# Expert rows scatter-added straight into the output with two tiles in flight, and an attention stage without its loop

### What is the reference?

```python
x = x + attention(layernorm(x), ctx, ctx, tau, delta, ...)     # out: (32, 128, 256)
# experts, on xt = layernorm(x) as 4096 rows
logits = xt @ router_w.T                                        # (4096, 8)
topk_vals, topk_idx = top_k(logits, 2)
g = sigmoid(topk_vals); g = g / (g.sum(-1, keepdims=True) + 1e-10)
for e in range(8):
    ge = sum(where(topk_idx == e, g, 0), -1)
    h = silu(xt @ w_gate[e]) * (xt @ w_up[e])                   # hidden width 512
    out = out + ge[:, None] * (h @ w_down[e])
x = x + out
```

### Which lines change?

Attention's finished rows go straight to the output tensor, and the experts' rows are added there too; `sums` and the final copy are gone. Rows that only fill up a tile are dropped by a bounds check on the row number. A scatter-add now waits for the tile two before it; it waits for the tile just before only where the expert changes between them, which the kernel reads for each tile from a small table made by VectorE. The first scatter-add also waits for that table. The attention stage's blocks 1 and 2 are written out.

```diff
-TABLE = 25
+TABLE = 28
...
-    sums = nc.dram_tensor("sums", (TOK + P, D), F32, kind="Internal").ap()
...
-    sums_of_batches = sums[0:TOK, :].rearrange("(b l) d -> l b d", l=L)
+    out_of_batches = out.rearrange("b l d -> l b d")
+    out_by_token = out.rearrange("b l d -> (b l) d")
...
-        def copy_out(eng, first, last):
-
-            for i in range(TPI):
-                eng.wait_ge(y_out[i], 16 * NT // TPI)
-            n = TOK // NOUT
-            for c in range(first, last):
-                eng.dma_start(out_rows_of(out)[c * n:(c + 1) * n, :], sums[c * n:(c + 1) * n, :]).then_inc(stored, 16)
-            eng.wait_ge(stored, 16 * NOUT)
...
-            copy_out(sp, 0, NOUT // 2)
+            for i in range(TPI):
+                sp.wait_ge(y_out[i], 16 * NT // TPI)
...
                     pool.wait_ge(y_ready, it * TPI + t + 1)
-                    if inside(it, TPI, t - 1, NT):
+                    if inside(it, TPI, t - 2, NT):
+                        pool.wait_ge(y_out[(t - 2) % TPI], it * 16 + 16 * ((t - 2) // TPI + 1))
+                    if isinstance(it, int) and it * TPI + t == 0:
+                        pool.wait_ge(x1_stored, 16 * NU)
+                        pool.wait_ge(table_step, TABLE)
+                    elif isinstance(it, int) and it * TPI + t <= TPI:
                         pool.wait_ge(y_out[(t - 1) % TPI], it * 16 + 16 * ((t - 1) // TPI + 1))
                     else:
-                        pool.wait_ge(x1_stored, 16 * NU)
+
+                        others = pool.value_load(others_i[0:1, bass.ds(it * TPI + t - 1, 1)], min_val=16,
+                                                 max_val=16 * NT // TPI)
+                        pool.wait_ge(y_out[(t - 1) % TPI], others)
                     pass_waits(pool)
                     pool.indirect_dma_start(
-                        sums[:, :], bass.IndirectOffsetOnAxis(ap=META[:, t % TPI, 1:2].bitcast(U32), axis=0),
-                        YS[:, t % TPI, :], None, compute_op=ALU.add).then_inc(y_out[t % TPI], 16)
+                        out_by_token, bass.IndirectOffsetOnAxis(ap=META[:, t % TPI, 1:2].bitcast(U32), axis=0),
+                        YS[:, t % TPI, :], None, bounds_check=TOK - 1, oob_is_err=False, compute_op=ALU.add
+                        ).then_inc(y_out[t % TPI], 16)
...
-            copy_out(act, NOUT // 2, NOUT)
...
         def attention_blocks(eng, step):
 
-            for it, first, end in ((-1, SPI // 2, SPI), (0, 0, SPI)):
-                for loc in range(first, end):
-                    step(it, loc)
-            with eng.Fori(1, NIT - 1) as it:
-                for loc in range(SPI):
-                    step(it, loc)
-            for it, first, end in ((NIT - 1, 0, SPI), (NIT, 0, SPI // 2 + 8)):
+            blocks = [(-1, SPI // 2, SPI)] + [(it, 0, SPI) for it in range(NIT)] + [(NIT, 0, SPI // 2 + 8)]
+            for it, first, end in blocks:
                 for loc in range(first, end):
                     step(it, loc)
...
-                        sp.dma_start(sums_of_batches[:, bass.ds(b, UB), :],
+                        sp.dma_start(out_of_batches[:, bass.ds(b, UB), :],
...
+            const(pool.iota(lap_i[:, :], [[16, NT // TPI], [0, TPI]], base=0, channel_multiplier=0))
...
+            dve.wait_ge(pool_const, 16)
+            dve.tensor_copy(lap_f[:, :], lap_i[:, :]).then_inc(table_step, 1)
+            dve.tensor_tensor(changes[:, 0:NT - 1], te_f[:, 1:NT], te_f[:, 0:NT - 1], ALU.is_gt).then_inc(table_step, 1)
+            dve.wait_ge(table_step, TABLE - 1)
+            dve.scalar_tensor_tensor(out=others_i[:, 0:NT - 1], in0=changes[:, 0:NT - 1], scalar=16.0,
+                                     in1=lap_f[:, 0:NT - 1], op0=ALU.mult, op1=ALU.add).then_inc(table_step, 1)
```

More of the change, by code:

```diff
@@ L196, in build @@
         upto_i = sb("upto_i", [1, NE], I32)
+        lap_i = sb("lap_i", [1, NT], I32)
+        lap_f = sb("lap_f", [1, NT])
+        changes = sb("changes", [1, NT])
+        others_i = sb("others_i", [1, NT], I32)
         tr_i = sb("tr_i", [1, NT], I32)
@@ L288, in build @@
         x1_stored = sem("x1_stored")
-        stored = sem("stored")
         def tile_blocks(eng, step):
@@ L301, in tile_blocks @@
                     step(it, loc)
-        NOUT = 8
-        def copy_out(eng, first, last):
-            for i in range(TPI):
-                eng.wait_ge(y_out[i], 16 * NT // TPI)
-            n = TOK // NOUT
-            for c in range(first, last):
-                eng.dma_start(out_rows_of(out)[c * n:(c + 1) * n, :], sums[c * n:(c + 1) * n, :]).then_inc(stored, 16)
-            eng.wait_ge(stored, 16 * NOUT)
-        def out_rows_of(t):
-            return t.rearrange("b l d -> (b l) d")
         def pad_regions(eng, experts):
```

### What did one profiled run look like?

One profiled execution on the slowest core, in us unless ns is written; L12 is line 12 of the kernel. 1 busy time (PEld: TensorE's weight loads), 2 busy tenths in 40 slices (PEclk: granted clock), 3 DMA queues, 4 the chain that ended last, 5 costly groups with the idle time before them and its releaser, 6 DMA issues. The chain is left out here.

```text
span 801.1 us, 21198 instructions
## 1 busy us (share of the span) xinstructions
PE 693.3 (87%) x6795; PEld 601.7 (75%) x6796; DVE 400.7 (50%) x959; ACT 334.7 (42%) x648; POOL 350.7 (44%) x531
## 2 busy tenths in 40 slices
PE   4799999997999999974099999999999799999930
PEld 3688888886888888863088888888888688888820
DVE  4366676765667677654334444443434244444410
ACT  2366666665676767561033323232323123232200
POOL 3135457575475757565403323233323233333430
PEclk9799999998999999996599999999999899999985
DMA  4224445463618181714593454536364533333227
GB/s 141 83 65 181 138 176 196 155 218 128 217 55 310 48 293 40 277 42 119 138 346 57 94 165 98 161 53 204 59 198 98 150 52 56 53 58 58 28 33 216
DMA packets 54538, 105.26 MB, mean 131 GB/s; under 512 B 6456, under 2 KB 44608, under 8 KB 50752
## 3 DMA queue, kind: packets, MB, share of 16 engines
q1 hardware_dynamic: 29952, 74.20, 26.2%
q0 software_dynamic: 13440, 17.90, 13.5%
q10 hardware_dynamic: 11072, 12.14, 5.6%
HBM read 57.99 MB, written 50.43 MB: 135 GB/s over the span
## 5 line engine op out<-in xcount | busy, mean ns | idle before, releaser
L371 POOL DMA_INDIRECT sums<-V,META x72 | 111.7, 1551 | 257.1 <-issue 214.8
L495 PE MATMUL PS<-W,XST_high 128*128 x576 | 187.4, 407 | 0.0
L429 DVE TENSOR_TENSOR w_raw<-PS,w_raw 128x512 f32<-128x512 f32 x72 | 49.8, 692 | 174.4 <-ACT w_raw L403 174.4
L495 PEld LDWEIGHTS PS<-W,XST_high 128*128 128x128 f32 x576 | 104.7, 192 | 19.3
L521 PE MATMUL PS<-W,HST_high 128*128 x576 | 112.9, 294 | 6.5 <-DVE V L444 6.3
L403 ACT ACTIVATE w_raw<-PS 128x512 f32<-128x512 f32 x72 | 43.1, 599 | 173.3 <-PE PS L495 173.3
L495 PE MATMUL PS<-W,XST_low 128*128 x288 | 114.1, 396 | 0.0
L1064 ACT ACTIVATE AT<-PS,delta_col 128x1024 f32<-128x1024 f32 x64 | 71.4, 1116 | 62.9 <-PE PS L1206 61.5
L521 PEld LDWEIGHTS PS<-W,HST_high 128*128 128x128 f32 x576 | 89.2, 191 | 7.3 <-issue 7.1
L860 DVE TENSOR_REDUCE NM<-PS 128x8 f32<-128x1024 f32 x64 | 78.0, 1219 | 17.5 <-PE PS L1199 16.3
L521 PE MATMUL PS<-W,HST_low 128*128 x288 | 81.7, 284 | 0.0
(11 more groups left out here) (163 smaller groups left out, 1289.7 us busy)
## 6 DMA issues: line engine op xcount, KB each, us to landing
split_weights<-W SPq DMA_DIRECT2D x14, 1536.0 KB
W<-split_weights SPq DMA_DIRECT2D x14, 1536.0 KB, 8.5
XP<-routed_rows ACTq DMA_DIRECT2D x72, 129.0 KB, 2.1
X<-in_x_dram SPq DMA_DIRECT2D x16, 256.0 KB, 2.8
CTX<-in_ctx_dram SPq DMA_DIRECT2D x16, 256.0 KB, 3.5
w_raw<-in_L_ffn_w_gate_dram SPq DMA_DIRECT2D x8, 512.0 KB
w_raw<-in_L_ffn_w_up_dram SPq DMA_DIRECT2D x8, 512.0 KB
w_raw<-in_L_ffn_w_down_dram SPq DMA_DIRECT2D x8, 512.0 KB
```

The costliest lines, as they stand in the source:

```text
L371: pool.indirect_dma_start(sums[:, :], bass.IndirectOffsetOnAxis(ap=META[:, t % TPI, 1:2].bitcast(U32), axis=0), YS[:, t % TPI, :], None, c ...
L429: dve.tensor_tensor(HS[:, t % 2, :], bank(2 * (t % 2) + 1), SG[:, t % 2, :], ALU.mult).then_inc(h_ready, 1)
L495: ins = pe.matmul(bank(2 * (t % 2) + n), XST[a][:, t % 2, k * P:(k + 1) * P], W[:, bass.ds(w0 + (b * EW + (2 * k + n) * F), F)], start=(k ...
```

### How fast was the old version?

| | |
|---|---|
| time, median of 3 (lowest, highest) | 804.31 us (803.37, 804.98) |
| profiled execution, its own time | 802.85 us |
| its span | 801.1 us |
| TensorE busy / GpSimd busy, of the span | 693.3 us (87%) / 350.7 us (44%) |
| mean granted TensorE clock | 0.944 |
| DMA bytes | 105.26 MB |

### What did the forecast say?

Bounds: TensorE through nearly all of both stages, and at the end GpSimd's scatter-add chain with the copy behind it. 804.3 - 25.5 (end) - 6 (attention loop) - 4 (expert stage) + 0.5 (added work) is about 769 us, range 760 to 780.

### Did it help?

New time over old: 0.9481, so faster.

The changed kernel takes 761.75 us (761.1 to 764.75), before 804.0 us on the same chip: a ratio of 0.9481 (95% interval 0.9453 to 0.9508), 42 us faster. The profiled execution took 761.27 us with a span of 759.5 us, 41.6 us less than before.

The account below looks back on a forecast made before the run.

Parts of the forecast that it names:

- The end: After the last tile: last scatter-add lands near 775.5 us with two tiles in flight; copy and backlog give back about 25.5 us.
- The attention loop: Between 192 and 204 us: writing out the loop removes its branch back, 3.5 us idle and 2.5 low clock, 6 us.
- The expert stage: Between 624 and 644 us: if the scatter chain causes the loss, two tiles in flight may hide half of 8, 4 us.
- The work added: Three small table operations, plus a register load and bounds check for each scatter-add: 0.5 us on the path.
- The way to a slower kernel: Register load, bounds check and colliding read-modify-writes raise scatter-add pitch from 4.6 to over 5.2 us: some 808 us; slower 0.04.

### Why was the prediction right, and which of its steps missed?

769 us were forecast in a range of 760 to 780, and 761.75 us were measured. The direction and the mechanisms of the end and of the attention loop were right; two of the three terms were put too small, and the expert stage lost its time by another mechanism than the one named.

**The main cause.** Of the 41.6 us that the profiled spans differ by, 30.9 come from the scatter-adds and the copy behind them. In what follows the stage is the expert stage from its first SiLU to its last, and the lag of a scatter-add is the time from its tile's scaling by VectorE to its start. Before, each scatter-add had to land before the next was issued. By itself this chain is fast enough: 4.6 us a tile against TensorE's 4.85. But each of the last five experts' weight loads made one landing 4 to 7 us later, the lag reached 23 us, and GpSimd, waiting for the landing, did not reach the small copy of gate weights that VectorE needs for a later tile. TensorE stood still and lost 7.1 us in the stage; 12.4 us of lag stood at the last tile, 10.7 more than after the change; and from the last scatter-add's start to the end it took 13.1 us more, as the copy came behind. With these five loads cut to a sixteenth in the kernel before (which leaves out most of these experts' weights, but none of the engines' work), the stage fell from 356.9 to 349.8 us and the last lag to 4.8. With one tile in flight put back into the changed kernel, the lag grew to 23.7 us and the time from 761.75 to 788.57 us. With the internal tensor and the copy put back into it, and nothing else, the time was 776.13 us and the stage as in the changed kernel.

**The end: 25.5 us forecast, 23.8 measured.** The forecast took away the copy and the backlog of scatter-adds, and let the kernel end where the last scatter-add lands. The mechanism held. The copy was put at 15 us and takes 15.4 from its first issue to its last landing, but its removal freed only 13.1: the changed kernel still takes 3.8 us from the last landing to its end, which the forecast put at nothing (its last scatter-add lands 1.0 us faster than the last one before). The backlog gave 10.7, about what was forecast for it. The last tile was ready at 769.1 us, not 771, and from the start of the last scatter-add to the end pass 6.5 us, not 4.5.

**The attention loop: 6 us forecast, 8.7 measured.** The hole between 192 and 204 us was read rightly as the loop's branch back: 6.3 us. What the forecast left out was the rest of the loop: intervals between exponentials in it, and a few next to it, are up to 0.4 us longer, 2.4 us in all. That computed addresses and waits are the reason was not tested. Writing the stage out alone in the kernel before took it from 313.8 to 304.6 us, third to last exponential. The Trainium skill, in "Runtime: NRT & Kernel Launch", section "Instruction fetch mechanics", says that a taken branch whose target is not in the current window of two pages has to fetch it before it goes on. The trace agrees as far as it shows: TensorE waits 3.6 us at the first matmul of the loop's body for nothing that the trace names, and the other engines wait behind it. In the two kernels with this loop that were profiled, the records of the DMA engines have a packet of 16 KB of instructions that starts 0.6 us after TensorE stops, at 192.19 us in the kernel before and 197.79 us in the one with small weight loads. In the expert loop, for which they have no instruction packet from 513 to 735 us, a turn costs 1.2 to 1.6 us. Such packets also come every 4 to 14 us where nothing branches, so that TensorE waits for this one is likely, but not shown.

**The expert stage: 4 us forecast, 7.1 measured.** This was half of a guess: the lost time between 624 and 644 us might be the scatter chain's, so half of 8 us was taken. It was the chain's, and the stage gained 7.1 us. That the term was of the right size at all is partly luck, as its mechanism was wrong. The forecast took the wait of VectorE for a wait for a free row buffer; by the trace the buffer had been free for over 16 us at each of these waits, and VectorE went on 0.1 us after the copy of gate weights that stands behind the scatter-add in GpSimd's program. How much TensorE loses through this depends on where the loads meet the chain: in four kernels with one tile in flight and the full loads the stage took 352.0, 352.2, 356.9 and 361.8 us, with two in flight 349.8 and 350.1.

**What the forecast did not contain.** The profiled execution after reached the third exponential of its attention stage 2.2 us earlier than the one before. Over the profiled executions of all seven kernels this start varies by 8 us, so nothing shows the 2.2 us to be part of the change; as far as they are in the measured time, which lies near the lower end of the range, that is chance. The work added was put at 0.5 us; from the last exponential to the first SiLU, where the table is made, the changed kernel takes 0.2 us more.

**The way to a slower kernel.** Forecast as the strongest was that register load, bounds check and two adds at once raise the chain's pitch, the time from one scatter-add's start to the next, above 5.2 us, for some 808 us. The price follows from no number that was given: 71 steps of 5.2 us from the first scatter-add's start at 403.94 us, with the 6.5 us behind the last, end at 780 us, before any delay by the loads. The median pitch after is 4.84 us, close to the 4.87 us that TensorE takes for a tile. With the bounds check alone, in the kernel before with its attention stage written out, the pitch was 4.62 us, against 4.54 without it. The register load was not measured alone. In quiet stretches a scatter-add starts 1.4 to 1.5 us after its tile is ready in the changed kernel, and 0.8 us in the kernel before with small loads; TensorE does not wait for it there.

### What carries over to other kernels?

A chain of dependent DMAs that is a little faster than the compute can still set the end (here 4.6 us a step against 4.85): follow its lag through each bulk load, do not only compare its mean pitch with the compute's, and let two be in flight where the data permits. Where an engine waits for a landing, look at what stands behind the wait in its program; a small copy that another engine needs is held up with it. A hardware loop is worth pricing at its branch back (here 6.3 us, and 7.6 in another kernel) and in its body (2.4 us).

### What did the runs show of the hardware that was not expected?

- In the kernel before, a scatter-add of 128 rows of 1 KB that overlaps with 3 MB of weight loads lands 7.9 to 11.2 us after its start instead of 3.8, and the next starts 8.7 to 12.0 us after it instead of 4.6. In the changed kernel two that are out together beside such a load land 1.4 us apart, and from the next start to the one behind it pass 1.9 us.
- From a landing to the next scatter-add's start GpSimd takes 0.76 to 0.78 us with one wait, 0.82 with a bounds check, and 0.94 with a second wait as well.
- The branch back of the attention loop leaves TensorE idle for 3.6 us; after it, in the 6 us from 198 us on, the mean granted clock is 0.58, close to the lower of its two levels (1.2 of 2.4 GHz). A turn of the expert loop costs 1.2 to 1.6 us.
- The time to the first exponential ranged from 36.3 to 42.7 us over seven profiled executions of kernels that are the same up to there but for a few small operations. It has to be taken out before the times of two single executions are compared.
